# The down product three tiles behind the up product in place of four, and the scatter in the same step

## The edit

The down product of a tile moves from the step four tiles later to the step three tiles later; GpSimd's step gathers first and then scatters tile t - 3. The tails of the engines after the loop follow. Scatters of tiles past the last filled one count as having another expert than the one before.

```diff
@@ -191,7 +191,7 @@
         share = sb("share", [P, T, E])
         tok_i = sb("tok_i", [P, SLOT_TILES], i32)
         row_i = sb("row_i", [P, SLOT_TILES], i32)
-        last_rows = sb("last_rows", [P, 2 * GATHERS], i32)
+        last_rows = sb("last_rows", [P, 2 * GATHERS - 1], i32)
         same_f = sb("same_f", [1, SLOT_TILES])
         other_base = sb("other_base", [1, SLOT_TILES + 1])
         other_i = sb("other_i", [1, SLOT_TILES], i32)
@@ -504,13 +504,13 @@
             g.wait_ge(tab_rd, 4)
 
             def step(t):
-                if t == 4:
-                    g.wait_ge(o_st, 48)
-                if t >= 4:
-                    scatter(t - 4, t % 2, row_i[:, t - 4:t - 3])
                 g.wait_ge(e_tr, t + 1)
                 g.wait_ge(e_h, t + 1)
                 gather(t + GATHERS)
+                if t == 3:
+                    g.wait_ge(o_st, 48)
+                if t >= 3:
+                    scatter(t - 3, (t - 3) % 2, row_i[:, t - 3:t - 2])
 
             first = FIRST + LAST
             for t in range(first):
@@ -520,11 +520,11 @@
                 with g.If(k - u > 0):
                     for t in range(first, first + GROUP):
                         step(GROUP * u + t)
-            rest = 2 * GATHERS
-            g.tensor_copy(last_rows[:], row_i[:, bass.ds(GROUP * k + (first - 4), rest)]).then_inc(lr_rd, 1)
+            rest = 2 * GATHERS - 1
+            g.tensor_copy(last_rows[:], row_i[:, bass.ds(GROUP * k + (first - 3), rest)]).then_inc(lr_rd, 1)
             g.wait_ge(lr_rd, 1)
-            for t in range(first - 4, first - 4 + rest):
-                j = t - (first - 4)
+            for t in range(first - 3, first - 3 + rest):
+                j = t - (first - 3)
                 scatter(GROUP * k + t, t % 2, last_rows[:, j:j + 1])
             for p in range(2):
                 g.wait_ge(y_st[p], 16 * (GROUP // 2 * k + (first + 5 - p) // 2))
@@ -770,8 +770,8 @@
             put_y(tl - 3, k)
             for t in (tb, tl):
                 copy_h(GROUP * k + t, t % 2)
-            for t in (tl - 2, tb, tl):
-                put_y(t, k)
+                put_y(t - 1, k)
+            put_y(tl, k)
 
 
         @block.tensor
@@ -980,8 +980,8 @@
             def step(t, s, gathered):
 
                 e = expert_of(t)
-                if not isinstance(t, int) or t >= 4:
-                    down(t - 4, s % 2, expert_of(t - 4))
+                if not isinstance(t, int) or t >= 3:
+                    down(t - 3, (s + 1) % 2, expert_of(t - 3))
                 if gathered is not None:
                     transposes(t + 1, (s + 1) % GATHERS, gathered)
                 if not isinstance(t, int) or t >= 2:
@@ -997,8 +997,8 @@
             tb, tl = FIRST, FIRST + 1
             step(GROUP * g + tb, tb, 16 * g + 16 * ((tb + 1) // GATHERS + 1))
             step(GROUP * g + tl, tl, None)
-            for t in range(tl - 3, tl + 1):
-                if t in (tl - 2, tl - 1):
+            for t in range(tl - 2, tl + 1):
+                if t < tl:
                     h_transposes(GROUP * g + t + 1, (t + 1) % 2)
                 down(GROUP * g + t, t % 2, expert_of(GROUP * g + t))
 
@@ -1304,9 +1304,9 @@
             st.link(v.tensor_tensor(cmp_s, iota_s[0:1, :].unsqueeze(2).to_broadcast([1, SLOT_TILES, E]),
                                     tend[0:1, :].unsqueeze(1).to_broadcast([1, SLOT_TILES, E]), ALU.is_ge))
             st.link(v.tensor_reduce(te_f[:], cmp_s, AX.X, ALU.add))
-            st.link(v.tensor_scalar(te_f[:], te_f[:], float(E - 1), None, ALU.min))
-            v.tensor_copy(te_i[:], te_f[:]).then_inc(tab_rd, 1)
+            v.tensor_scalar(te_i[:], te_f[:], float(E - 1), None, ALU.min).then_inc(tab_rd, 1)
             st.link(v.tensor_tensor(same_f[:, 1:], te_f[:, 1:], te_f[:, 0:SLOT_TILES - 1], ALU.is_equal))
+            st.link(v.scalar_tensor_tensor(same_f[:, 1:], te_f[:, 1:], E - 0.5, same_f[:, 1:], ALU.is_lt, ALU.mult))
             st.mark(v.scalar_tensor_tensor(other_i[:, 1:], same_f[:, 1:], -16.0, other_base[:, 0:SLOT_TILES - 1], ALU.mult, ALU.add))
 
             st.mark(v.tensor_scalar(when[:, 0, 3:], tend[0:1, 2:E - 1], -float(AHEAD), 0.0, ALU.add, ALU.max))
```

## The computation

```python
logits = h @ gate_w                       # h = layernorm(x), 2048 rows of 512
scores = sigmoid(logits)
_, selected = top_k(scores + expert_bias, 2)
top = take_along_axis(scores, selected, 1); top = top / (top.sum(-1) + 1e-20)
shared = silu(h @ shared_gate) * (h @ shared_up) @ shared_down
comb = zeros((T, 16)).at[arange(T)[:, None], selected].add(top)
for e in range(16):
    g, u = split(h @ experts_gate_up[e], 2)          # 512 -> 256 + 256
    routed += comb[:, e:e+1] * (silu(g) * u @ experts_down[e])   # 256 -> 512
x = x + shared + routed
```

## The kernel as it stood

| What | Value |
|---|---|
| Median of three runs | 500.61 us (498.43 to 502.81) |
| The profiled execution | 502.48 us, its span 500.8 us |
| TensorE busy | 363.1 us (73%), mean granted clock 0.897 |
| TensorE from 290 to 310 us | 19.00 us busy, 93 matmuls |
| TensorE from 390 to 410 and from 410 to 430 us | 15.34 and 15.10 us busy |
| DMA share from 390 to 410 us | 0.85, 257 GB/s |
| Scatters (L471) before the tail | x31, GpSimd busy 51.1 us, idle before them 62.8 us |
| Last scatter issued | 489.10 us |

### One profiled run, no edit

One profiled execution on the slowest core, in us unless ns is written; L12 is line 12 of the kernel. 1 busy time (PEld: TensorE's weight loads), 2 busy tenths in 40 slices (PEclk: granted clock), 3 DMA queues, 4 the chain that ended last, 5 costly groups with the idle time before them and its releaser, 6 DMA issues.

```text
span 500.8 us, 7645 instructions
## 1 busy us (share of the span) xinstructions
PE 363.1 (73%) x1592; PEld 251.3 (50%) x1593; DVE 296.6 (59%) x711; ACT 239.2 (48%) x469; POOL 211.1 (42%) x173
## 2 busy tenths in 40 slices
PE   3940006589945999956898899999999786978820
PEld 3310004364413556635567778877777564856610
DVE  0998986799996623999743223255574663373300
ACT  3786759346415636550343324535756534634310
POOL 2040000271320075770873255576677782474231
PEclk9995556899995999996979999999999998999975
DMA  8910000130000272230048668975888887775441
GB/s 240 382 63 0 0 0 1 41 130 1 1 0 1 106 248 88 97 82 1 13 157 283 197 157 184 224 183 104 214 205 178 300 213 220 193 195 105 58 63 21
DMA packets 33223, 61.97 MB, mean 124 GB/s; under 512 B 5104, under 2 KB 6384, under 8 KB 33200
## 3 DMA queue, kind: packets, MB, share of 16 engines
q1 hardware_dynamic: 24464, 40.94, 24.0%
q0 software_dynamic: 8736, 20.77, 21.4%
HBM read 42.70 MB, written 19.01 MB: 123 GB/s over the span
## 4 chain that ended last, share of the span: by engine, by line
PE 26%; DMA 20%; DVE 19%; issue 19%; POOL 8%; ACT 4%; DVEq 1%; POOLq 1%; SPq 0%; ACTq 0%
DMA out<-y,row_i 10%; DVE ctx_sb L1073 5%; DMA out<-y,last_rows 5%; PE ps_s L820 3%; PE ps_gu L856 3%; PE ps_s L804 3%; PE ps_gu L857 3%; PE ps_gu L858 3%; DMA xg<-z_dram,tok_i 3%; DVE ctx_sb L1159 2%; DVE gT L1150 2%; DVE m L1155 2%; PE ps_s L818 2%; PE ps_y L856 2%; POOL xg L457 2%
## 5 line engine op out<-in xcount | busy, mean ns | idle before, releaser
L471 POOL DMA_INDIRECT out<-y,row_i x31 | 51.1, 1647 | 62.8 <-DMA out<-y,row_i 34.1
L457 POOL DMA_INDIRECT xg<-z_dram,tok_i x39 | 67.6, 1733 | 20.6 <-issue 9.9
L1346 DVE TENSOR_TENSOR xl<-ps_s,xh 128x512 fp32r<-128x512 f32 x39 | 26.9, 690 | 81.0 <-ACT xh L682 80.8
L856 PE MATMUL ps_gu<-w_high,xh 128*128 x156 | 65.3, 419 | 1.5 <-issue 0.9
L857 PE MATMUL ps_gu<-w_low,xh 128*128 x156 | 61.4, 394 | 0.0
L858 PE MATMUL ps_gu<-w_high,xl 128*128 x156 | 61.4, 394 | 0.0
L1264 DVE TENSOR_TENSOR w_low<-w_raw,w_high (+1 forms) x16 | 54.2, 3391 | 12.2 <-issue 10.1
L659 ACT ACTIVATE w_high<-w_raw (+1 forms) x16 | 44.3, 2771 | 20.0 <-DMA w_raw<-in_L_ffn_experts_down 15.0
L737 ACT ACTIVATE y<-ps_y 128x512 f32<-128x512 f32 x39 | 23.1, 593 | 57.2 <-DMA out<-y,row_i 32.4
L436 POOL TENSOR_TENSOR hb<-sg,upc 128x256 f32<-128x256 f32 x16 | 14.6, 913 | 75.6 <-ACT upc L641 75.5
L431 POOL TENSOR_SCALAR z_sb<-x_sb,rstd,nb 128x512 f32<-128x512 f32 x16 | 14.3, 907 | 68.1 <-DVE nb L1212 62.5
(11 more groups left out here) (236 smaller groups left out, 791.2 us busy)
## 6 DMA issues: line engine op xcount, KB each, us to landing
w_raw<-in_L_ffn_experts_gate_up SPq DMA_DIRECT2D x16, 1024.0 KB
w_raw<-in_L_ffn_experts_down SPq DMA_DIRECT2D x16, 512.0 KB
x_sb<-in_x SPq DMA_DIRECT2D x4, 1024.0 KB, 9.5
z_dram<-z_sb SPq DMA_DIRECT2D x16, 256.0 KB, 2.5
out<-x_sb SPq DMA_DIRECT2D x2, 2048.0 KB, 11.3
xg<-z_dram,tok_i POOLq DMA_INDIRECT x39
w_sh<-in_L_ffn_shared_gate_w SPq DMA_DIRECT2D x1, 512.0 KB, 13.5
w_sh<-in_L_ffn_shared_up_w SPq DMA_DIRECT2D x1, 512.0 KB, 11.6
```

The costliest lines, as they stand in the source:

```text
L457: g.indirect_dma_start(out=xg[:, t % GATHERS, :], out_offset=None, in_=z_dram, in_offset=bass.IndirectOffsetOnAxis(ap=tok_i[:, t:t + 1], a ...
L471: g.indirect_dma_start(out=out, out_offset=bass.IndirectOffsetOnAxis(ap=slots, axis=0), in_=y2[:, p, :], in_offset=None, compute_op=ALU.ad ...
L856: mm(bank, high[:, ks], w_of(w[0], k), start=(k == 0), stop=False)
L1346: v.tensor_tensor(xl[:, s, :], ps_s[s][:], xh[:, s, :].bitcast(f32), ALU.subtract).then_inc(e_xl, 1)
```

## A guess before measuring

TensorE was taken to set the pace up to about 390 us, late expert-weight reloads after it. Stalls of 4.52 and some 5.2 us, together 9.7 us, would go, 8 us kept: 492.5 us, range 485 to 502 us.

## On the chip

Change in run time: +1.6%.

The changed kernel takes 509.39 us (median of ten runs, 504.46 to 511.50) against 500.94 us for the kernel before (ten runs too): a ratio of 1.016, with an interval of 1.012 to 1.020. It is slower by 1.6%, where faster by 1.6% was forecast. The profiled execution took 507.29 us, its span 505.6 us.

The account below looks back on a forecast made before the run.

Parts of the forecast that it names:

- TensorE sets the pace up to about 390 us: Expert loop: TensorE is busy 19.00 of 20 us between 290 and 310 us, about 5.2 us a step; later, weight reloads lag.
- The change adds and removes no work: Expert loop: work stays the same; each down product comes one step earlier, so a reload it holds can go sooner.
- The order on GpSimd's queue stays: GpSimd's queue: still scatter, gather, scatter, gather; only the result to be scattered is ready sooner; no size given.
- The gain, 9.7 us of ScalarE's stalls gone and 8 us of it kept: ScalarE's weight splits: 4.52 us stall vanishes, 7.47 us one shrinks by some 5.2; 8 of 9.7 us reach the end, 1.6%.
- a step of 5.2 us: Weight reloads after about 390 us: one held back by a down product can go about 5.2 us earlier.
- The way to slower that was named: Scatter-held copy delays TensorE by the down product: 1 us in each of 11 waits, 507 us; slower by over 1%: 0.11.
- the 32.4 us of held copies in 11 waits: ScalarE's result copy waiting for its buffer, placed in the last 40 us: 32.4 us in 11 waits.
- the chain of the last 40 us: Kernel's end: scatters wait for each other's landing and move only as a whole, so not all the gain arrives.

## Review

### Why the prediction was wrong

The main cause of the 1.6% is the place of the down product. In the kernel before it needed, at the head of a step, a low half that had been ready for a step; moved three tiles behind, it needs the one (of the gated rows, what rounding to the high part leaves) that VectorE makes in the step just past, from a copy that stands in ScalarE's queue behind the result copy and the weight split. TensorE's waits for the low half rose from 2.9 us in 2 steps to 26.4 us in 24. With TensorE's order alone put back they fell to 1.2 us and the kernel to 1.007 of the time before; with that order alone changed they were 28.0 us, and the kernel 1.011. By point estimates the order is about 0.9 to 1.1 of the 1.6%. In the profiled executions the loss shows more sharply: from the scatter of tile 0 to that of tile 20 it took 102.1 us before and 111.1 us after, 102.8 us with TensorE's order alone put back and 111.6 us with that order alone changed. So in the stretch where TensorE sets the pace its order is nearly the whole loss, and GpSimd's order, gathering before scattering, under 1 us of it. The rest, 0.5 to 0.7% by the ratios, lies within the intervals, and its cause stays open: with TensorE's order put back the time was lost later, from tile 20 to the last scatter (111.2 us against 105.1), and GpSimd's new order and the new rule for scatters past the last filled tile were not tried one by one.

Point by point:

- "TensorE sets the pace up to about 390 us": right, and it should have settled the matter. Where an engine is busy 96 of 100 us, a change that takes work out of its cover costs at once: from 290 to 390 us it was busy 88.3 us after.
- "The change adds and removes no work", each down product only comes one step sooner: right as far as work goes, and this is the step that failed. It counted what comes sooner from the product (the reload) and not what the product needs sooner. The transposes of the gated rows wait for the same low half in both kernels; before, the down product and the gathered rows' transposes went ahead of them and covered the delay, and now they stand behind it. In one held step of each trace the next up product came 0.7 us after the low half before and 2.4 us after it now.
- "The order on GpSimd's queue stays": scatters and gathers do come in the same sequence in both programs. Up to tile 20 the queue's new step costs under 1 us; whether it costs more behind that is open.
- The gain, 9.7 us of ScalarE's stalls gone and 8 us of it kept: the stalls went as forecast (4.52 to 0.71 us, 7.47 to 1.40 us, all waits for down weights 15.0 to 3.5 us), but the worth was mis-sized. From the scatter of tile 20 to the last one the changed kernel, in its profiled execution, took 103.9 us against 105.1, so 1.1 us of the 8 came out at the end. With the reload's second half put back by one product the changed kernel went from 1.016 to 1.025 (by the medians from 1.017 to 1.020), so the sooner reloads are worth an estimated 0.3 to 0.9%, 1.5 to 4.5 us, which the overlapping intervals don't show for certain. The second half itself came 3.9 us sooner behind the first, where a step of 5.2 us was forecast. Behind 430 us the scatters wait for each other's landing: the last eight are issued within 30.7 us in both kernels.
- The way to slower that was named, a copy held by a scatter that delays TensorE by a product, an estimated 1 us in each of 11 waits: the right kind of path, with the wrong condition and half the count. TensorE waits for the low half, whose copy stands behind the held one, and not for the held copy itself; a wait costs 1.1 us (26.4 over 24); and there are 24 of them, as weight splits do the same as scatters. By the timelines 9 of the 24 (9.6 us) follow a held copy, 14 (15.5 us) a split on ScalarE or VectorE, and the last (1.3 us) is in the tail; the division is rough, as several follow both. It had a chance of 0.11.

One reading behind the forecast was wrong too: the 32.4 us of held copies in 11 waits were put into the chain of the last 40 us. In the kernel before none of the eleven lies there. Eight, 22.1 us, lie before 375 us, where TensorE sets the pace, and three between 440 and 458 us. The first and the last of the eight (timeline of ScalarE):

```profile
286.68 0.60 ACT L737 ACTIVATE y<-ps_y 128x512 f32<-128x512 f32 x1 [1.61 <-DMA out<-y,row_i]
374.75 0.60 ACT L737 ACTIVATE y<-ps_y 128x512 f32<-128x512 f32 x1 [2.00 <-DMA out<-y,row_i]
```

There the down product at the head of the step covered most of what they cost (without the holds the kernel before took 1.001 of its time), and that cover is what the change took away.

The two sources were taken away one after the other. With four result buffers in place of two, copies were held 0.5 us in place of 37.1, the waits fell to 18.7 us and the time to 1.004; the same buffers gave the kernel before nothing (1.001). With the weight splits also moved behind the copies no such wait was left and the time was 0.992, against 0.996 for the same edits on the kernel before (medians 501.98 and 501.87 us): three and four behind then take the same time within what is measured. So the early product isn't slow in itself. It has no slack against a queue that is served in order.

The Trainium skill, Perfetto Trace Analysis, section Optimization Strategy, says to find the gaps on the engine that is optimized and the semaphore that blocks it there. Here the gaps are TensorE's 24 waits of 26.4 us, and VectorE's low half ends them. It also says that a gap which repeats on that engine can mean that there isn't enough buffer space. Here that was a part of it: doubling the result buffers took 7.7 of the 26.4 us of waits, and moving the splits in the order of two queues the rest.

### What to carry to other kernels

A product that is moved one step earlier in a software pipeline needs its inputs earlier by all the work that it overtakes. Before counting what it releases, follow each input back through the queue of the engine that makes it, and ask what can stand ahead of it there: here a copy held up to 4.8 us by a landing DMA and a 2.8 us weight split in ScalarE's queue, and a 3.4 us one in VectorE's. A step of slack on the engine that sets the pace is worth keeping until those are out of the way.

### What the runs showed of the hardware

GpSimd's DMA issues take longer when they start beside a weight split on VectorE. In the kernel before a gather's issue takes mostly 0.99 us, but eleven gathers and scatters of the loop took 2.84 to 3.97 us, and each ran beside VectorE's subtraction for a weight split and ended 0.85 to 1.45 us after it. Timeline of the kernel before, one such pair:

```profile
385.67 3.36 DVE L1264 TENSOR_TENSOR w_low<-w_raw,w_high  x1 [0.80 <-issue]
385.93 3.97 POOL L457 DMA_INDIRECT xg<-z_dram,tok_i  x1 [0.31 <-issue]
```

VectorE ends at 389.03 us, the issue at 389.90. The one that starts first seems to go on unhindered: a gather issued at 422.14 us, 0.02 us ahead of such a subtraction, took 0.99 us. The Trainium skill, Advanced Engine Details and Errata, section GPSIMD Details, says that GpSimd shares a read and a write interface with VectorE, which conflicts with VectorE instructions of two SBUF inputs. This subtraction has two such inputs, and the trace agrees.
